# Row maxima of two heads in one buffer, read by one instruction, in an attention kernel

## The diff under test

`maximum` reduces both banks of `maxima_ps` (two heads, 2 x 375 columns) in one instruction, and `score_for_maximum` fills both banks after one wait. A step has two fills instead of four. The semaphores count 4 rather than 8 for each pair of steps. In a step TensorE's order becomes: even slot, fill 0, scores 0, value matmuls of the step before, fill 1, scores 1, odd slot. VectorE's order of slots and other work stays as it was: the maxima of heads 0 and 1 where head 0 was, those of heads 2 and 3 where head 2 was, after the odd slot.

```diff
--- before.py
+++ after.py
@@ -510,24 +510,25 @@
                 if i in NAME_AT and live(it, STAGE_OF[NAME_AT[i]]):
                     work(NAME_AT[i], it)
 
-            def score_for_maximum(n, u, m, parity):
+            def score_for_maximum(n, j, m, parity):
 
                 q, t = divmod(n, TILES)
-                if n % (STEPS // 2) == 0 and u == 0:
+                if n % (STEPS // 2) == 0 and j == 0:
                     half = n // (STEPS // 2)
                     pe.wait_ge(stack_loaded[half], (m + 1) * (STACK_DMAS * 16))
 
-                if u >= 2:
-                    pe.wait_ge(max_taken[n // 2], m * 8 + (4 * (n % 2) + u - 1))
+                if j == 1:
+                    pe.wait_ge(max_taken[n // 2], m * 4 + (2 * (n % 2) + 1))
                 elif n > 0:
                     e = n - 1
-                    pe.wait_ge(max_taken[e // 2], m * 8 + (4 * (e % 2) + u + 3))
+                    pe.wait_ge(max_taken[e // 2], m * 4 + (2 * (e % 2) + 2))
                 elif not isinstance(m, int) or m > 0:
-                    pe.wait_ge(max_taken[STEPS // 2 - 1], m * 8 + (u - 1))
-                head = 4 * q + u
-                nc.tensor.matmul(maxima_ps[0:P, u % 2, 0:T], q_stack[parity][0:ROWS, head, tile_cols(t)],
-                                 k_stack[parity][0:ROWS, head // 2, :], start=True, stop=True)\
-                    .then_inc(max_ready[n // 2], 1)
+                    pe.wait_ge(max_taken[STEPS // 2 - 1], m * 4)
+                for g in range(2):
+                    head = 4 * q + 2 * j + g
+                    last = nc.tensor.matmul(maxima_ps[0:P, g, 0:T], q_stack[parity][0:ROWS, head, tile_cols(t)],
+                                            k_stack[parity][0:ROWS, head // 2, :], start=True, stop=True)
+                last.then_inc(max_ready[n // 2], 1)
 
             def scores(n, k, s, parity):
 
@@ -571,19 +572,15 @@
                         score_for_maximum(n, 0, m, 1 - parity)
                     if live(it, SCORES):
                         scores(n, 0, s, parity)
+                    if n > 0 and live(it, SCORES):
+                        weigh_values(n - 1, s, parity)
+                    if n == 0 and live(it, OUTPUT):
+                        weigh_values(STEPS - 1, it + OUTPUT, 1 - parity)
                     if live(it, MAXIMA):
                         score_for_maximum(n, 1, m, 1 - parity)
                     if live(it, SCORES):
                         scores(n, 1, s, parity)
                     slot(2 * n + 1, it)
-                    if live(it, MAXIMA):
-                        score_for_maximum(n, 2, m, 1 - parity)
-                    if n > 0 and live(it, SCORES):
-                        weigh_values(n - 1, s, parity)
-                    if n == 0 and live(it, OUTPUT):
-                        weigh_values(STEPS - 1, it + OUTPUT, 1 - parity)
-                    if live(it, MAXIMA):
-                        score_for_maximum(n, 3, m, 1 - parity)
 
             run_iterations(pe, iteration)
 
@@ -707,14 +704,14 @@
                 nc.vector.memset(values[p][:, :, :, D + 1:32], 0.0)
                 nc.vector.memset(values[p][:, :, :, D:D + 1], 1.0).then_inc(values_open, 1)
 
-            def maximum(n, u, m):
+            def maximum(n, j, m):
                 q, t = divmod(n, TILES)
-                if n % (STEPS // 2) == 0 and u == 0 and (not isinstance(m, int) or m > 0):
+                if n % (STEPS // 2) == 0 and j == 0 and (not isinstance(m, int) or m > 0):
 
                     dve.wait_ge(shift_step[n // (STEPS // 2)], m * SHIFT_STEPS)
-                dve.wait_ge(max_ready[n // 2], m * 8 + (4 * (n % 2) + u + 1))
-                head = 4 * q + u
-                nc.vector.tensor_reduce(maxima[:, t, head:head + 1], maxima_ps[0:P, u % 2, 0:T], axis=AX.X, op=ALU.max)\
+                dve.wait_ge(max_ready[n // 2], m * 4 + (2 * (n % 2) + j + 1))
+                head = 4 * q + 2 * j
+                nc.vector.tensor_reduce(maxima[:, t, head:head + 2], maxima_ps[0:P, :, 0:T], axis=AX.X, op=ALU.max)\
                     .then_inc(max_taken[n // 2], 1)
 
             def scan(direction, d):
@@ -861,8 +858,8 @@
                     for u in range(4):
                         if u == 2:
                             slot(2 * n + 1, it)
-                        if live(it, MAXIMA):
-                            maximum(n, u, it + MAXIMA)
+                        if u % 2 == 0 and live(it, MAXIMA):
+                            maximum(n, u // 2, it + MAXIMA)
                         for work, which, stage in extras.get((n, u), ()):
                             if live(it, stage):
                                 work(which, it + stage)
@@ -899,7 +896,7 @@
                 step = lambda k: b * SHIFT_STEPS + k
                 done = shift_step[half]
                 part = lambda i: shift_parts[:, half, :, i, :]
-                wait_alone(pool, max_taken[STEPS // 4 - 1 if half == 0 else STEPS // 2 - 1], b * 8 + 8, passed)
+                wait_alone(pool, max_taken[STEPS // 4 - 1 if half == 0 else STEPS // 2 - 1], b * 4 + 4, passed)
                 if not isinstance(b, int) or b > 0:
                     wait_alone(pool, filled[f"shift{half}"], b, passed)
                 ts(shift_rest[:, :, :], maxima[:, :, HH * half:HH * (half + 1)], -1.0, 0.0, ALU.mult, ALU.add).then_inc(done, 1)
```

## The computation

```python
sim = jnp.einsum('bghnd,bhsd->bghns', q, k) / scale   # 375 x 375 for each head
attn = jax.nn.softmax(sim, axis=-1)
out = jnp.einsum('bghns,bhsd->bghnd', attn, v)
```

## Baseline

| quantity | value |
|---|---|
| median of 3 runs | 1916.51 us |
| the profiled execution: its own time, its span | 1918.3 us, 1916.4 us |
| granted TensorE clock, mean | 0.981 |
| TensorE matmuls busy | 1609.9 us (84%) |
| VectorE busy | 1555.5 us (81%) |
| ScalarE busy | 1384.6 us (72%) |
| GpSimd busy | 954.5 us (50%) |
| stretch 500 to 900 us: TensorE, VectorE, ScalarE busy | 369.40, 348.43, 316.21 us |
| same stretch: granted clock, DMA share | 0.99, 0.34 |

### Its profile

How to read it: one execution, slowest core, us unless ns; L and a number is a source line. 1 busy time by engine, 2 the same in 40 slices (tenths; PEclk the granted TensorE clock), 3 DMA queues, 4 the chain that set the end, 5 groups by cost and what they waited for, 6 DMA issues and landing times. The chain is left out here.

```text
span 1916.4 us, 38288 instructions
## 1 busy us (share of the span) xinstructions
PE 1609.9 (84%) x10466; PEld 939.2 (49%) x10466; DVE 1555.5 (81%) x3877; ACT 1384.6 (72%) x2893; POOL 954.5 (50%) x1518
## 2 busy tenths in 40 slices
PE   0489999999999999999999999999838878777776
PEld 0244455445554444454455554454325656655665
DVE  4378888888888888888888888888538888888885
ACT  2248778787787777877877778877747777777774
POOL 1345555655656565656655656555324343433342
PEclk9999999999999999999999999999969999999998
DMA  3223323333233333333332333333000000001001
GB/s 138 77 80 102 101 78 101 86 93 107 79 98 88 90 98 92 90 96 90 90 100 79 90 96 90 91 95 88 20 33 17 29 28 24 24 26 30 24 24 33
DMA packets 115014, 139.57 MB, mean 73 GB/s; under 512 B 8581, under 2 KB 101349, under 8 KB 114466
## 3 DMA queue, kind: packets, MB, share of 16 engines
q1 hardware_dynamic: 114978, 139.15, 26.2%
HBM read 68.81 MB, written 70.31 MB: 73 GB/s over the span
## 5 line engine op out<-in xcount | busy, mean ns | idle before, releaser
L717 DVE TENSOR_REDUCE maxima<-maxima_ps 125x1 f32<-125x375 f32 x1536 | 789.5, 541 | 120.9 <-PE maxima_ps L528 116.3
L594 ACT ACTIVATE probs<-scores_ps 125x750 f32<-125x750 f32 x768 | 589.7, 791 | 88.5 <-PE scores_ps L545 85.6
L528 PE MATMUL maxima_ps<-k_stack,q_stack 96*125 96x375 bf16 x1536 | 542.6, 360 | 94.5 <-DVE maxima L717 73.9
L528 PEld LDWEIGHTS maxima_ps<-k_stack,q_stack 96*125 96x125 bf16 x1536 | 209.0, 136 | 478.2 <-DVE maxima L717 356.3
L545 PE MATMUL scores_ps<-q_stack,k_stack 99*125 99x375 bf16 x1536 | 378.2, 328 | 3.0 <-ACT probs L594 1.8
L561 PE MATMUL heads_ps<-probs,values 125*32 125x375 f32 x3072 | 324.3, 494 | 0.0
L1330 POOL TENSOR_SCALAR f_product_ints<-f_product,f_product_small 125x1024 f32<-125x1024 f32 x96 | 108.0, 1125 | 264.4 <-DVE f_product_small L1264 264.4
L545 PEld LDWEIGHTS scores_ps<-q_stack,k_stack 99*125 99x125 bf16 x1536 | 208.1, 138 | 33.1 <-ACT probs L594 7.2
L1123 PE MATMUL gate_up_ps<-f_gu,f_x_ints_t 128*125 128x512 bf16 x768 | 183.9, 382 | 1.0 <-ACT f_x_ints_t L1198 0.6
L1143 PE MATMUL down_ps<-f_down,f_product_t 128*125 128x256 bf16 x768 | 102.7, 277 | 57.5 <-DVE f_result L1271 56.2
L1249 DVE SCALAR_TENSOR_TENSOR f_product<-gate_up_ps,f_gate_up_scale,f_silu 125x512 f32<-125x512 f32 x192 | 135.4, 745 | 16.8 <-ACT f_silu L1186 12.0
(11 more groups left out here) (134 smaller groups left out, 2755.4 us busy)
## 6 DMA issues: line engine op xcount, KB each, us to landing
q_stack<-q_scratch SPq DMA_DIRECT2D x64, 562.5 KB, 4.7
q_scratch<-parts SPq DMA_DIRECT2D x64, 281.2 KB, 3.2
k_stack<-k_scratch SPq DMA_DIRECT2D x64, 281.2 KB, 5.2
q_scratch<-parts SPq DMA_DIRECT2D x64, 187.5 KB, 3.9
out<-f_result SPq DMA_DIRECT2D x32, 375.0 KB
k_scratch<-parts SPq DMA_DIRECT2D x32, 281.2 KB, 3.3
x_sb<-x SPq DMA_DIRECT2D x32, 187.5 KB, 4.6
k_scratch<-parts SPq DMA_DIRECT2D x32, 187.5 KB, 3.9
```

Of the source, the lines that this page charges most:

```text
L528: nc.tensor.matmul(maxima_ps[0:P, u % 2, 0:T], q_stack[parity][0:ROWS, head, tile_cols(t)], k_stack[parity][0:ROWS, head // 2, :], start=T ...
L594: nc.scalar.activation(probs[:, n % TILES, 2 * k:2 * k + 2, :], scores_ps[0:P, k, :, 0:T], ACT.Exp, scale=float(D) ** -0.5).then_inc(probs ...
L717: nc.vector.tensor_reduce(maxima[:, t, head:head + 1], maxima_ps[0:P, u % 2, 0:T], axis=AX.X, op=ALU.max)\
```

## A guess before measuring

VectorE was taken to bind the attention stage. An iteration would take 40.1 + 7 = 47 us against 40.0, and 7 us over 31 full iterations is 217 us, so 2,130 us was predicted, range 2,020 to 2,235.

## Timing with the edit

The edit cost 18.5% of the run time.

The changed kernel takes 2266.85 us, the median of 4 runs (2259.2 to 2280.2), against 1915.6 us of the kernel before beside it (4 runs, 1909.11 to 1916.63). The ratio is 1.185, 95% interval 1.178 to 1.192. It is 351 us slower, and outside the predicted range of 2,020 to 2,235 us.

The account below looks back on a forecast made before the run.

Parts of the forecast that it names:

- VectorE binds the stage: In the attention stage, until about 1,380 us, VectorE was taken as the limit, busy 348.43 of 400 us.
- The merged reduction: On VectorE, 750 columns should take 0.93 us where two reductions take 1.08, saving 3.6 us an iteration, 115 in all.
- Reading and refilling in turn: VectorE and TensorE wait for each other: reduction 0.93, refill 0.64, semaphores about 0.1 us, 1.67 us a pair.
- Five odd slots: TensorE issues the slot last, VectorE handles it before the maxima: near 1.5 us each, 5 to 7 us for five.
- Scans, scalings and other maxima: VectorE's other work, where longer than a refill, was to add 1 to 2 us an iteration.
- The value matmuls between the fills: On TensorE, they were to cover most of the first reduction and so add little.
- The sum: Per iteration of the attention stage, 40.1 + 7 = 47 us against 40.0; over 31 full iterations 217 us.
- The way to the other side: VectorE's other work fills the refills nearly whole: 39 us an iteration, kernel about 1,885 us; chance of faster 0.06.

## Afterwards

### Why the prediction was wrong

The direction was right and the size was not: 2,130 us were forecast, with 2,235 as the upper end, and 2266.85 were measured. The main cause is the order in TensorE's queue. Each step's odd slot (transposes or projections that VectorE or ScalarE empties) was issued behind the second fill and the scores, while VectorE still handled the slot before it read that fill. With only this one call moved in the kernel before, and both banks kept, the time rose by a factor of 1.138 (1.131 to 1.145), about 260 of the 351 us.

- **VectorE binds the stage.** Not shown for the kernel before. Between 500 and 900 us VectorE was busy 348.43 of 400 us, but TensorE, by its modelled ends, 369.40, and no run takes work from either of them there. In the changed kernel neither binds by its work: VectorE is busy 66% of the span and TensorE 73%.
- **The merged reduction takes 0.93 us and saves 0.15 us a pair, 115 us in all.** The duration was right, 0.934 us; the saving was too high. All reductions together fell from 789.5 to 717.3 us: 72 us, 0.09 us a pair, 2.2 us an iteration. The forecast counted two reductions as twice 0.541 us, but two in a row overlap, and a pair took 1.03 (789.5 us for 768 pairs). The Trainium skill, "VectorE: DVE Perf Modes", section "The TRN2 errata — SBUF-src ops pay a fixed extra latency per instruction", has (N + 151) / 0.96 ns for an fp32 elementwise add; taken as an estimate for a reduction, it gives 938 ns for 750 columns, near the 934 of the trace.
- **Reading and refilling in turn take 1.67 us a pair, 40.1 us an iteration, so the saving is gone at once.** The mechanism was right, the size a little high: 1.57 us, 37.7 us an iteration, because two fills of the maxima are ready 0.57 us behind their first weight load, not 0.64, and that load starts 0.06 us behind the reduction, not 0.1. With the merged buffer alone, in the old order of slots and values, the kernel took 1991.69 us (1.042). In that order the single buffer costs about 80 us.
- **Five odd slots add 5 to 7 us an iteration.** This is the step that failed, by its size and by what it left out. By the starts of the reductions the loops with these five slots took 8.0 us more than bare ones, so 1.6 us a slot. The forecast's own price of one, 1.5 us, was nearly right, but five of them are 7.5 us, and it wrote 5 to 7. And not five but seven slots were late: the forecast put the two even slots that VectorE empties at nothing, and they added 2.5 us. All slots pass through one bank, and an even slot can only be filled when the odd one before it is emptied. In one step TensorE waited 1.23 us until ScalarE had copied the odd slot, and VectorE then waited 1.30 us for the even one. So the slots cost 10.5 us an iteration, where at most 7 were allowed.
- **Scans, scalings and other maxima add 1 to 2 us.** Too low as well: all loops without a slot of VectorE's took 3.3 us more than bare ones.
- **The late slot was charged to the missing buffer.** The forecast's sum began with a loop that a second bank would have opened, and put the slots on top. The runs show that the order needs no partner: with TensorE's new order and the old two banks the kernel took 2282.89 us (1.197), no less than the whole change. Two banks don't help an engine that waits, in its own order, for something else than their contents.
- **The value matmuls between the fills add little.** Right here: moved back behind the slot, the changed kernel took 2293.16 us, no less than 2266.85.
- **The sum, 47 us an iteration and 7 us over 31 iterations.** The terms as written, 40.1 with 5 to 7 and 1 to 2, make 46 to 49 us; 47 was taken. Measured are 37.7 + 8.0 + 2.5 + 3.3, about 51.4 us by the reductions' starts and 51.2 by their count, 10.8 more than the 40.4 before; over 32 iterations that is 346 of the 351 us. That the forecast lies only 137 us too low is in part luck: the loop was priced 2.4 us too high, about as much as the even slots that were left out.
- **The way to the other side, a loop whose refills are filled by other work.** It did not happen. Even in the old order VectorE idled 6.5 us an iteration for the maxima with the merged buffer, against 3.1 before. Halving the columns that a reduction reads in the changed kernel took 9.4 us an iteration off VectorE's reductions and gave only 4.5 back, as VectorE reached the late slots sooner and waited there (one run).

What stays open is the share that lies between the slot moved alone (1.138) and the full new order with two banks (1.197). By the traces VectorE idled as long for slots in both (10.1 and 9.6 us an iteration), but 5.3 instead of 3.1 us for the maxima in the second. Pairing the fills, the place of the values and a granted clock of 0.957 instead of 0.979 all differ there. Open is also why the kernel with the merged buffer and the odd slot moved ahead of the second fill, behind only the first scores, takes 124 us more than the one with the merged buffer in the old order. The trace puts most of it down to TensorE waiting, in the steps of two odd slots, until ScalarE had emptied the shared bank (1.57 us in one of them), with the second fill queued behind; no run isolates this.

### What to carry to other kernels

When two engines pass several kinds of work between them in fixed order, compare the two orders position by position: here an item that the consumer handled before X but the producer issued after X cost the consumer an idle wait (1.49 us in one step of the kernel with the slot alone moved) and then its own time (0.86 us) before X, though X had two buffers. A single shared bank behind such items spreads a delay to the next one, and it can hold up an item that is issued too early. And when a merged instruction saves 0.09 us, first write down the loop that it closes (read, release, refill, signal), here 1.57 us against 1.67 us for a pair in the whole iteration of the kernel before: that left 2.4 us an iteration for VectorE's other 10 us.

### What the runs showed of the hardware

A loop between VectorE and TensorE over one buffer is very regular here: 0.94 us of reading, 0.06 us to TensorE's weight load, 0.57 us from there through two matmuls of 375 columns to the next read. Two reductions of 375 columns take 1.03 us together, though the mean of one is 0.541, as two in a row overlap; one instruction over both saves 0.09 us and not 0.15. TensorE's busy share fell from 84% to 73% and the mean granted clock stayed at 0.978 against 0.981, so the loss is waiting, not the clock.
